# Two chunks instead of four in plain float32, one normalization on VectorE, and a different last block

**Profile.** The page is one execution under the profiler, slowest core; times in us unless marked ns, Lnnn a source line. Parts: engine busy times, 40 slices in busy tenths (PEclk is TensorE's granted clock), DMA queues, the critical chain, the costliest instruction groups (busy, mean ns, idle before and its releaser), DMA issues.

```text
span 687.0 us, 9978 instructions
## 1 busy us (share of the span) xinstructions
PE 680.7 (99%) x3094; PEld 560.9 (82%) x3094; DVE 556.9 (81%) x1079; ACT 390.8 (57%) x536; POOL 13.8 (2%) x35
## 2 busy tenths in 40 slices
PE   8999999999999999999999999999999999999997
PEld 5788888888888888888888888888888888888885
DVE  6986679569866966886697679679988999999996
ACT  5887433641653364245427433753886767777774
POOL 0100000000000000000000000000001000000000
PEclk9999999999999999999999999999999999999999
DMA  8995443453345245434524543595689989999961
GB/s 331 397 368 180 164 150 116 165 179 115 122 154 182 92 153 161 144 120 155 183 95 149 171 146 111 176 295 170 218 318 413 336 308 326 412 409 410 409 265 31
DMA packets 47546, 151.15 MB, mean 220 GB/s; under 512 B 5104, under 2 KB 9360, under 8 KB 47520
## 3 DMA queue, kind: packets, MB, share of 16 engines
q1 hardware_dynamic: 46144, 146.56, 59.9%
q0 software_dynamic: 1376, 4.29, 1.7%
HBM read 144.54 MB, written 6.29 MB: 220 GB/s over the span
## 4 chain that ended last, share of the span: by engine, by line
PE 98%; DMA 1%; DVE 0%; ACT 0%; issue 0%; SPq 0%; ACTq 0%; DVEq 0%
PE bank L949 29%; PE bank L951 29%; PE bank L950 29%; PE bank L1005 2%; PE bank L1044 2%; PE bank L994 2%; PE bank L992 2%; PE bank L991 2%; PE bank L1019 1%; DMA adj_raw<-adj_t 1%; PE bank L1012 1%; PE bank L1106 0%; DVE node_b_new L934 0%; DVE normed L939 0%; ACT act_f L441 0%; ACT act_hi L443 0%
## 5 line engine op out<-in xcount | busy, mean ns | idle before, releaser
L651 DVE TENSOR_TENSOR adj_lo<-adj_raw,adj_hi 128x1024 fp32r<-128x1024 f32 x220 | 264.6, 1221 | 42.1 <-ACT adj_hi L427 39.2
L427 ACT ACTIVATE adj_hi<-adj_raw 128x1024 fp32r<-128x1024 f32 x188 | 198.0, 1063 | 156.2 <-PE bank L951 154.0
L949 PE MATMUL bank<-adj_hi,h_hi 128*128 128x512 f32 x504 | 199.3, 396 | 0.1
L951 PE MATMUL bank<-adj_hi,h_lo 128*128 128x512 f32 x504 | 196.3, 390 | 0.0
L950 PE MATMUL bank<-adj_lo,h_hi 128*128 128x512 f32 x504 | 196.2, 389 | 0.0
L951 PEld LDWEIGHTS bank<-adj_hi,h_lo 128*128 128x128 f32 x504 | 94.6, 188 | 20.0
L949 PEld LDWEIGHTS bank<-adj_hi,h_hi 128*128 128x128 f32 x504 | 94.7, 188 | 19.6 <-ACT act_hi L443 0.5
L950 PEld LDWEIGHTS bank<-adj_lo,h_hi 128*128 128x128 f32 x504 | 94.7, 188 | 18.5
L949 PE MATMUL bank<-adj_hi,x_hi 128*128 128x512 f32 x248 | 97.0, 391 | 0.0
L951 PE MATMUL bank<-adj_hi,x_lo 128*128 128x512 f32 x248 | 96.5, 389 | 0.0
L950 PE MATMUL bank<-adj_lo,x_hi 128*128 128x512 f32 x248 | 96.5, 389 | 0.0
(11 more groups left out here) (114 smaller groups left out, 572.5 us busy)
## 6 DMA issues: line engine op xcount, KB each, us to landing
adj_raw<-adj_t SPq DMA_DIRECT2D x224, 512.0 KB, 4.4
more_raw<-adj_t SPq DMA_DIRECT2D x32, 512.0 KB, 9.2
x_kept<-x_new POOLq DMA_DIRECT2D x8, 256.0 KB, 2.8
node_b_kept<-node_b_new POOLq DMA_DIRECT2D x8, 256.0 KB, 3.2
x<-x_kept SPq DMA_DIRECT2D x8, 256.0 KB, 4.0
node_b<-node_b_kept SPq DMA_DIRECT2D x8, 256.0 KB, 5.2
staged<-x SPq DMA_DIRECT2D x7, 256.0 KB, 10.1
y<-x SPq DMA_DIRECT2D x3, 512.0 KB, 11.3
```

Source lines behind the costliest of these rows:

```text
L427: nc.scalar.activation(adj_hi[:, c % RING, :], adj_raw[:, c % RAW_RING, :], ACT.Copy).then_inc(hi_ready, 1)
L651: nc.vector.tensor_tensor(adj_lo[:, c % RING, :], adj_raw[:, c % RAW_RING, :] if raw is None else raw, adj_hi[:, c % RING, :].bitcast(F32) ...
L949: nc.tensor.matmul(acc, hi, right_hi, start=start, stop=False)
L951: return nc.tensor.matmul(acc, lo, right_hi, start=False, stop=stop)
```

**Old kernel.**

- time, median of 3 runs: 688.69 us (688.54 to 689.23)
- the profiled execution: its own time, its span: 688.68 us, 687.0 us
- TensorE busy: 680.7 us (99%)
- VectorE busy: 556.9 us (81%)
- ScalarE busy: 390.8 us (57%)
- VectorE, ScalarE busy from 25 to 30 us: 4.86 and 4.97 of 5 us
- DMA share of that stretch: 1.03, 383 GB/s
- granted TensorE clock: 0.998

**Reference program.**

```python
h  = relu(layernorm(x))
a1 = 2 * (adj @ h);  a2 = 2 * (adj @ x2)          # eps is 0
for i in range(3):
    a1 = relu(a1 @ W1[i].T + b1[i]);  a2 = relu(a2 @ W2[i].T + b2[i])
x  = x + concat(a1, a2) @ Wm.T + bm
h  = relu(layernorm(x))
node = h @ W1_                                     # 16 wide
y  = einsum('nk,nkf->nf', node, einsum('nc,kcf->nkf', h, W2_))
out = x + relu(adj @ y + node @ b)
```

**Modification.**

`PLAIN` goes from 4 to 2, so chunks 2 and 3 of block 0 are split like the others. VectorE normalizes group 1 in place of ScalarE, without the clip, which the rounding (now Relu) and the split add. There are three buffers for the normalized groups in place of two, and the `h_lo` part of group 0 is made after those of groups 1 and 2. The loads of chunks 2 and 3 go ahead of those of groups 2 and 3 of `x`. ScalarE reads each finished accumulator once and rounds from the copy; TensorE waits for that first reading. In the last block VectorE joins `node_b + x0` during chunk 5, TensorE adds the sum to the output bank by a product with the identity, the turning back becomes an accumulating matmul, and VectorE does one operation a half: max(bank, x0), as relu(v) + x0 = max(v + x0, x0).

```diff
+H_LO_ORDER = (1, 2, 0, 3, 4, 5, 6, 7)
-    PLAIN = 4
+    PLAIN = 2
-        normed_x = [normed, x0_new]
+        normed_x = [normed, x0_new, node_b_new]
...
-            load_x(2)
             load_chunk(0, 2)
             load_chunk(0, 3)
+            load_x(2)
...
-                take_act((acc_h, acc_x2)[br][:], br, ACT.Copy, scale=rows[:, D + br:D + br + 1])
+                nc.scalar.activation(act_f32[:, br, :], (acc_h, acc_x2)[br][:], ACT.Copy,
+                                     scale=rows[:, D + br:D + br + 1]).then_inc(act_f32_ready[br], 1)
+                sc.wait_ge(act_f32_ready[br], b * (LAYERS + 1) + 1)
+                nc.scalar.activation(act_hi[:, br, :], act_f32[:, br, :], ACT.Copy).then_inc(act_hi_ready[br], 1)
...
-                if g >= 2:
-
-                    sc.wait_ge(h_lo_ready, g - 1)
+                old = g - len(normed_x)
+                if old >= 0:
+                    sc.wait_ge(h_lo_ready, H_LO_ORDER.index(old) + 1)
...
             def h_hi_part(g):
-                normalize_x(g)
-                h_round(g)
+                if g == 1:
+                    sc.wait_ge(second_normed, 1)
+                else:
+                    normalize_x(g)
+                    sc.wait_ge(normed_ready, g + 1)
+                nc.scalar.activation(h_hi[:, tiles_of(g), :], normed_x[g % len(normed_x)][:], ACT.Relu).then_inc(h_hi_ready, 1)
...
-            work = plan([(4, lambda: x2_hi_part(2)), (4, lambda: h_hi_part(2)), (5, lambda: x2_hi_part(3)),
+            work = plan([(2, lambda: h_hi_part(1)), (3, lambda: root(2, batch_tiles(2))), (3, lambda: x2_hi_part(2)), (4, lambda: h_hi_part(2)), (5, lambda: x2_hi_part(3)),
...
-            h_hi_part(1)
-            root(2, batch_tiles(2))
...
+            def normalize_second():
+                for j in range(TILES, 2 * TILES):
+                    done = nc.vector.tensor_scalar(normed_x[1][:, j - TILES, :], y[:, j, :], mean[:, j:j + 1],
+                                                   rstd[:, j:j + 1], ALU.subtract, ALU.mult)
+                done.then_inc(second_normed, 1)
...
-            work = plan([(4, lambda: x2_lo_part(2)), (4, lambda: h_lo_part(2)),
+            work = plan([(2, lambda: h_lo_part(1)), (2, lambda: x_halves(2)),
+                         (2, lambda: x_halves(3)), (2, lambda: x_moments(2)), (3, lambda: x2_lo_part(2)),
+                         (3, lambda: x_scale(2)),
+                         (4, lambda: h_lo_part(2)),
                          (4, lambda: x_halves(4)), (4, lambda: x_halves(5)), (5, lambda: x_moments(3)),
-                         (5, lambda: x2_lo_part(3)), (6, lambda: h_lo_part(3)), (6, lambda: x_scale(3)),
+                         (5, lambda: x2_lo_part(3)), (5, lambda: h_lo_part(0)), (6, lambda: h_lo_part(3)), (6, lambda: x_scale(3)),
...
-            x2_lo_part(0)
             x_halves(1)
             x_moments(1)
+            x2_lo_part(0)
             x_scale(1)
-            h_lo_part(0)
+            normalize_second()
             x2_lo_part(1)
-            x_halves(2)
-            x_halves(3)
-            x_moments(2)
-            h_lo_part(1)
-            x_scale(2)
...
+                    if b == BLOCKS - 1 and c == 5:
+
+                        t = slice(b * TILES, (b + 1) * TILES)
+                        nc.vector.tensor_tensor(node_b[:, t, :], node_b[:, t, :], x0[:, t, :],
+                                                ALU.add).then_inc(joined, 1)
...
-                nc.vector.tensor_tensor(biased_y[:, own, :],
+                nc.vector.tensor_tensor(out_buf[parity][:, own, :],
                                         out_acc[parity - half][:].rearrange("p (t d) -> p t d", t=TILES)[:, own, :],
-                                        node_b[:, t, :], ALU.add).then_inc(biased, 1)
-                ve.wait_ge(biased, b + 1 + half)
-                ve.wait_ge(out_stored[parity], (b - parity) * 8 + 16)
-                nc.vector.scalar_tensor_tensor(out_buf[parity][:, own, :], biased_y[:, own, :], 0.0, x0[:, t, :],
-                                               ALU.max, ALU.add).then_inc(out_ready, 1)
+                                        x0[:, t, :], ALU.max).then_inc(out_ready, 1)
...
-                    pe.wait_ge(act_hi_ready[0], before * LAYERS + 1)
+                    pe.wait_ge(act_f32_ready[0], before * (LAYERS + 1) + 1)
...
+            pe.wait_ge(joined, 1)
+            for half in range(2):
+                own = slice(half * TILES // 2, (half + 1) * TILES // 2)
+                pe.wait_ge(out_ready, BLOCKS - 1 + half)
+                nc.tensor.matmul(out_acc[1 - half][:, own.start * P:own.stop * P], ident[:],
+                                 node_b[:, (BLOCKS - 1) * TILES + own.start:(BLOCKS - 1) * TILES + own.stop, :],
+                                 start=True, stop=False)
...
-                    done = nc.tensor.transpose(out_acc[1 - half][:, cols], act_f32[:, 1, cols], ident[:])
+                    done = nc.tensor.matmul(out_acc[1 - half][:, cols], act_f32[:, 1, cols], ident[:], start=False,
+                                            stop=(j % 2 == 1))
```

More of the change, by code:

```diff
@@ L212, in two_layer_graph_kernel @@
         shift_ready = sem("shift_ready")
+        second_normed = sem("second_normed")
         scale_ready = sem("scale_ready")
@@ L247, in two_layer_graph_kernel @@
         out_ready = sem("out_ready")
+        joined = sem("joined")
         out_stored = [sem(f"out_stored{n}") for n in range(2)]
@@ L521, in normalize_x @@
                 sc.wait_ge(shift_ready, BATCH_OF[g] + 1)
-                if g >= 2:
-                    sc.wait_ge(h_lo_ready, g - 1)
-                if 0 <= g - 2 < PLAIN * PER_CHUNK // TILES:
-                    sc.wait_ge(chunk_used, (g - 1) * TILES // PER_CHUNK)
+                old = g - len(normed_x)
+                if old >= 0:
+                    sc.wait_ge(h_lo_ready, H_LO_ORDER.index(old) + 1)
+                if 0 <= old < PLAIN * PER_CHUNK // TILES:
+                    sc.wait_ge(chunk_used, (old + 1) * TILES // PER_CHUNK)
                 for j in range(TILES):
                     col = slice(g * TILES + j, g * TILES + j + 1)
-                    done = nc.scalar.activation(normed_x[g % 2][:, j, :], x_tile(g * TILES + j), ACT.Relu,
+                    done = nc.scalar.activation(normed_x[g % len(normed_x)][:, j, :], x_tile(g * TILES + j), ACT.Relu,
                                                 bias=shift[:, col], scale=rstd[:, col])
-                done.then_inc(normed_ready, 1)
+                done.then_inc(normed_ready, 2 if g == 2 else 1)
             def h_hi_part(g):
-                normalize_x(g)
-                h_round(g)
-            def h_round(g):
-                sc.wait_ge(normed_ready, g + 1)
-                nc.scalar.activation(h_hi[:, tiles_of(g), :], normed_x[g % 2][:], ACT.Copy).then_inc(h_hi_ready, 1)
+                if g == 1:
[4 more added lines that the diff above has]
+                nc.scalar.activation(h_hi[:, tiles_of(g), :], normed_x[g % len(normed_x)][:], ACT.Relu).then_inc(h_hi_ready, 1)
             def pair_hi_part(n):
@@ L814, in h_lo_part @@
                 ve.wait_ge(h_hi_ready, g + 1)
-                nc.vector.scalar_tensor_tensor(h_lo[:, tiles_of(g), :], normed_x[g % 2][:], 0.0,
+                nc.vector.scalar_tensor_tensor(h_lo[:, tiles_of(g), :], normed_x[g % len(normed_x)][:], 0.0,
                                                h_hi[:, tiles_of(g), :].bitcast(F32), ALU.max,
                                                ALU.subtract).then_inc(h_lo_ready, 1)
+            def normalize_second():
[3 more added lines that the diff above has]
+                done.then_inc(second_normed, 1)
             def eps_plus_2():
@@ L932, in finish_half @@
                 ve.wait_ge(back_done, b + 1 + half)
-                ve.wait_ge(out_ready, b + 1 + half)
-                nc.vector.tensor_tensor(biased_y[:, own, :],
+                ve.wait_ge(out_stored[parity], (b - parity) * 8 + 16)
+                nc.vector.tensor_tensor(out_buf[parity][:, own, :],
                                         out_acc[parity - half][:].rearrange("p (t d) -> p t d", t=TILES)[:, own, :],
-                                        node_b[:, t, :], ALU.add).then_inc(biased, 1)
-                ve.wait_ge(biased, b + 1 + half)
-                ve.wait_ge(out_stored[parity], (b - parity) * 8 + 16)
-                nc.vector.scalar_tensor_tensor(out_buf[parity][:, own, :], biased_y[:, own, :], 0.0, x0[:, t, :],
-                                               ALU.max, ALU.add).then_inc(out_ready, 1)
+                                        x0[:, t, :], ALU.max).then_inc(out_ready, 1)
             for half in range(2):
@@ L969, in first_pass_chunk @@
                 if c == 0 and before is not None:
-                    pe.wait_ge(act_hi_ready[1], before * LAYERS + 1)
+                    pe.wait_ge(act_f32_ready[1], before * (LAYERS + 1) + 1)
```

(10 more changed lines are left out.)

**Predicted.** The prediction took TensorE, busy 99% of the span, as the bound, with VectorE holding it up in block 0. It summed 688.7 + 3.6 - 0.4 - 0.6 = 691.3 us, range 689.4 to 692.6.

**Outcome.** Run time went up by 0.51%.

The changed kernel takes 692.49 us (median of 6 runs, 692.41 to 692.96) against 688.96 us (6 runs, 688.54 to 689.35) for the kernel before: a ratio of 1.0051, 95% interval 1.0041 to 1.0062. It is slower by 3.5 us. Its profiled execution took 692.45 us with a span of 690.8 us, 3.8 us longer than the span of before. The granted TensorE clock is 1.0 (0.998 before), so the clock has no part in it.

A forecast was written before the change was run, and what follows sets the result against it.

The forecast's parts named there:

- What TensorE would gain from two more split chunks (1.4 us): Block 0, chunks 2 and 3: eight plain matmuls of 0.86 us become split ones of 0.68, which would give 1.4 us.
- VectorE has no room in block 0: Block 0 before chunk 5: VectorE gets 2.5 us more work against 0.3 us of slack, so TensorE starts chunk 5 later.
- ScalarE waits for the postponed `h_lo` of group 0: Block 0 behind chunk 5: ScalarE waits with group 3, and the delay grows from 2.5 to about 3.5 us by chunk 7.
- The delay in block 0, put at 3.6 us: Block 0: VectorE's added work and the postponed h_lo delay TensorE, adding 3.6 us to the time, a delay that stays.
- the four normalizations: Block 0, group 1 on VectorE: estimated at 0.2 us each, as the statistics of a tile take.
- The two gains (0.4 and 0.6 us): First block's end: early release of h's bank removes a 0.36 us stall; last block: shorter end, 0.6 us net.
- The strongest way to end not slower (689.0 us): VectorE packs without idle, block 0 loses only 1.3 us, gains cancel 1.0; chances 0.15 for the same, 0.06 for faster.

**Why the prediction was right, and where its sizes were off.**

The prediction said slower, 691.3 us in a range of 689.4 to 692.6; measured were 692.49 us.

**The main cause.** In block 0 (the first 57 us) TensorE multiplies as fast as VectorE delivers the low parts, and the change both gave VectorE more to do there and put its work in an order with longer waits. That cost 4.6 us; two parts of the change that act later gave back 1.1 to 1.3. Runs that undid one part after another, each on top of the one before, give this account, from the changed kernel down to the one that had only the two late parts:

| undone, cumulatively | us | step |
|---|---|---|
| nothing (the change) | 692.49 | |
| the `h_lo` of group 0 made before that of group 2 | 690.97 | 1.5 |
| four plain chunks in place of two | 689.68 | 1.3 |
| group 2's scale ahead of its `x2_lo` | 688.91 | 0.8 |
| group 1 normalized by ScalarE, its `h_lo` behind the statistics | 688.19 | 0.7 |
| block 0 wholly as before (loads, buffers) | 687.86 | 0.3 |

The late parts alone (the early release of the accumulators and the new last block) brought the kernel from 688.96, or 689.13 in the runs beside it, to 687.86 us. So block 0 lost 4.6 us and the late parts gained 1.1 to 1.3; the net is the 3.5 us measured. The kernels of 689.68 and 688.91 us leave out the clip of group 1, the others of the table do not. What the last 0.3 us belongs to stays open: it is no more than the spread between executions of one of these kernels. The steps hold in this order. The normalization alone put back on ScalarE in the changed kernel moved it by only 0.15 us (692.34), since the next wait on VectorE took what was freed.

**What TensorE would gain from two more split chunks (1.4 us).** The prediction gave this up against VectorE's delay, rightly: a split chunk takes 2.7 us against 3.4 plain, but after the plain matmuls TensorE stood 0.94 us before chunk 2, 1.12 before chunk 3 and 1.01 before chunk 5, each ended by `adj_lo`.

**VectorE has no room in block 0.** The prediction counted 2.5 us more work for VectorE ahead of chunk 5, against 0.3 us of slack. Right, and it gave the sign. It had `adj_lo` of chunk 3 end near 17.7 us and chunk 5 start near 25.0; they did at 18.31 and 25.63. With 1.56 us of statistics left out just ahead of chunk 5's `adj_lo`, in the kernel with the early `h_lo`, the time fell by 1.3 us.

**ScalarE waits for the postponed `h_lo` of group 0**, whose buffer group 3 takes, and the delay grows by 1.0 us behind chunk 5. Right as a mechanism: there were 3.00 us of idle time on ScalarE and 1.30 on VectorE behind it. Moved ahead of group 2's `h_lo`, the same instruction saved 1.5 us, all but 0.1 of it behind chunk 5. Put off behind chunk 5's `adj_lo`, it did not bring that chunk forward, since VectorE was idle for 1.25 us just before the `h_lo` of group 2.

**The delay in block 0, put at 3.6 us, was mis-sized: it was 4.7 us in the trace.** Of the missing 1.1 us, 0.6 was there at the first split chunk: `adj_lo` of chunk 2 was forecast to end near 13.6 us and ended at 14.17, and chunks 3 and 5 came 0.6 us later than forecast too. Two terms made it. VectorE was done with the scale of group 1 at 11.32 us, against 10.96 before; it took up the statistics of group 1 before the data had come and waited 0.71 us, with `x2_lo` of group 0, made there before, moved behind them. And the four normalizations kept VectorE 1.02 us (11.32 to 12.34), not 0.8. The other 0.5 us came behind chunk 5: the delay grew from 3.1 us there to 4.3 at chunk 7 and 4.7 at chunk 11, where the forecast had 2.5, 3.5 and no more. TensorE still waited for `adj_lo` at chunk 9, 0.3 us, which the forecast did not have. After such a wait the first two matmuls start 0.34 us apart (14.22 and 14.56), where others start 0.23 apart. Eight such first matmuls stand in block 0 of the changed kernel against one in the kernel before, but seven of them are followed by a further wait of TensorE for VectorE, in which their 0.11 us is lost anyway. The chain that ended last enters TensorE only with the eighth, at 38.62 us, so restarts explain about 0.1 to 0.2 us of the delay.

**The two gains (0.4 and 0.6 us).** These were the early release of the accumulators and the shorter last block. Right: by the rows of before and after, the end of block 0 gave back 0.4 us and the last block 0.5. The kernel with these parts alone gained 1.1 to 1.3 us by the medians, and in its trace 0.9 from the end of block 0 on.

**The strongest way to end not slower (689.0 us)** assumed that VectorE works without idle time and block 0 loses only 1.3 us. It did not: VectorE was idle for 1.25 and 1.30 us. With two plain chunks the lowest time measured of the full computation was 690.97 us, and 688.91 was reached only with four plain chunks, two pieces of VectorE's work moved and the clip of group 1 left out.

The Trainium skill, page "PSUM — Partial Sum Buffer", section "Engine vs sequencer instructions", says that the queues of ScalarE, VectorE and GpSimd are strictly first in, first out. The trace agrees: the `adj_hi` of chunk 5 was done at 23.12 us, but its `adj_lo` began at 24.37, behind statistics of 1.64 us, and they began only at 22.82, behind an `h_lo` that had waited 1.25 us. The Trainium skill, page "VectorE: DVE Perf Modes", section "The TRN2 errata — SBUF-src ops pay a fixed extra latency per instruction", says that small tiles pay a fixed latency for each instruction and advises 512 elements or more. The rows here agree: the same VectorE operation (a subtraction of two tensors) took 0.68 us for 512 columns and 1.22 for 1024, which leaves an estimated 0.14 us that does not grow with the size. Four normalizations of 128 columns took 1.11 us and one `h_lo` of 512 columns 0.68, but these are different operations, so not all of that difference need be the cost per instruction.

**What to carry to other kernels.**

When the main engine is nearly always busy, look up how far ahead its supplier finishes before giving the supplier more: here 0.3 us of slack turned a saving of 1.4 us on TensorE into a loss. In an in-order queue the place of a short instruction can cost more than the instruction: the same `h_lo` of 0.7 us cost 1.5 us in one place, and a scale behind an `x2_lo` of 0.7 us cost 0.8. Put first what another engine waits for (square roots, scales, the freeing of a buffer), and put fill-in work where the engine is idle anyway. It is worth timing a change of many parts part by part: the two late parts alone were faster than the kernel before (687.86 us).

**What the runs showed that was not expected.**

The two causes with the clearest sizes added almost exactly (1.31 and 1.29 us for the two chunks, 1.52 and 1.50 us for the `h_lo`), though both act through the same VectorE queue. A restart of TensorE after a wait of about 1 us, at a granted clock of 1.0, costs 0.11 us beyond the wait before matmuls are 0.23 us apart again; where another wait for the same supplier follows, it costs the kernel nothing. A VectorE normalization with two scalars per row took 340 ns for 128 columns, where the statistics of the same columns took 276 ns.
